# Attention in strips of 32 columns but for the scores, with values at each step, projections over five steps and the quantised units moved out of the last pair

## What was changed

The values, projections, output projection, bias product, selection and units use strips: each 128-column matmul is four matmuls of 32 columns with the same moving operand, on four column tiles. The scores keep their two tiles of 64 rows. The values of a step are issued at that step from the fourth key tile on, the denominators at every second step as before. A projection's eight contraction chunks are spread 2, 1, 2, 1, 2 over five steps (three of them before: 3, 3, 2), an output tile's eight over four steps (before: 4 and 4 over two). A unit is added at the last step of every 32, so that all 96 are done within the first seven pairs; the low-rank factors stand in zeroed tiles of 128 rows, loaded layer by layer, and the scaled weights no longer go through one shared buffer. The first MLP layer pair's second weight load is issued in the last pair, and GpSimd's additions of the bias to the residual stand in one loop.

```diff
 
+FIRST_CUTS = (0, 2, 5, 6, 6, 8)
+CUTS = (0, 2, 3, 5, 6, 8)
+OUT_CUTS = (0, 2, 4, 6, 8)
+ONE = (0, 8)
+
+
 def plan_last():
 
-
-    uses = [(5, 1, "SEL", 0), (6, 3, "OB", 0), (9, 1, "L", 0), (10, 3, "OB", 1)]
-    uses += [(n, 1, "L", 0) for n in (13, 16, 19, 22, 25)] + [(29, 3, "L", 0)]
+    uses = [(0, "OB", 0, FIRST_CUTS), (5, "SEL", 0, ONE), (6, "OB", 1, CUTS)]
     for q in range(1, 4):
         s0 = 32 * q
         if q > 1:
-            uses.append((s0 + 2, 3, "O", 0))
-        uses.append((s0 + 5, 1, "SEL", 0))
+            uses.append((s0, "O", 0, OUT_CUTS))
+        uses.append((s0 + 5, "SEL", 0, ONE))
         if q > 1:
-            uses.append((s0 + 6, 3, "O", 0))
-        uses.append((s0 + 9, 1, "L", 0))
-        for i, n in enumerate((10, 14, 18, 22, 26)):
-            uses.append((s0 + n, 3, "O", 0))
-            if i < (4, 3, 2)[q - 1]:
-                uses.append((s0 + n + 3, 1, "L", 0))
+            uses.append((s0 + 6, "O", 0, OUT_CUTS))
+            uses.append((s0 + 10, "O", 0, OUT_CUTS))
+        for n in (10, 14, 18, 22, 26)[q > 1:]:
+            uses.append((s0 + n, "O", 0, OUT_CUTS))
     return uses
 
 
@@ -61,12 +63,13 @@
         for b in range(5):
             if big:
                 kind, arg = big.pop(0)
-                uses.append((s0 + 6 * b, 5, kind, arg))
+                uses.append((s0 + 6 * b, kind, arg, FIRST_CUTS if b == 0 else CUTS))
             if b == 0:
                 if p > 0 or q > 0:
-                    uses.append((s0 + 5, 1, "SEL", 0))
+                    uses.append((s0 + 5, "SEL", 0, ONE))
...
+                uses.append((s0 + 5 + 6 * b, SINGLE[q][b - 1], 0, ONE))
+        uses.append((s0 + 31, "L", 0, ONE))
     return uses
...
-        for (s, ns, kind, arg) in plan_pair(p):
+        for (s, kind, arg, cuts) in plan_pair(p):
             if kind == "L":
+                if unit == 96:
+                    continue
                 arg = unit
...
+            def whole(t, dst, lhs, rhs, start, stop):
+
+                return t.matmul(dst, lhs, rhs, start=start, stop=stop)
+
+            def strips(t, dst, lhs, rhs, start, stop):
+
+                for i in range(4):
+                    ins = t.matmul(dst[32 * i:32 * i + 32, :], lhs[:, 32 * i:32 * i + 32], rhs,
+                                   start=start, stop=stop, tile_position=(0, 32 * i))
+                return ins
...
-                    last = t.matmul(
-                        bank[:, j * 256:j * 256 + 256],
+                    last = mm(
+                        t, bank[:, j * 256:j * 256 + 256],
                         XT[:, c * T + tok:c * T + tok + 128],
                         wvb[:, (p % 2) * 2048 + c * 256:(p % 2) * 2048 + c * 256 + 256],
-                        start=(c == 0), stop=(c == 7))
+                        c == 0, c == 7)
                 else:
                     w0 = (p % 2) * 2048 + (0 if kind == "Q" else 1024) + m * 128
-                    last = t.matmul(
-                        bank, wqk[:, w0:w0 + 128],
+                    last = mm(
+                        t, bank, wqk[:, w0:w0 + 128],
                         XT[:, m * T + arg * 512:m * T + arg * 512 + 512],
-                        start=(m == 0), stop=(m == 7))
+                        m == 0, m == 7)
...
                 prep = sb(e2, "prep", [128, 8192], BF16)
-                lab = prep[:, 0:2048]
                 qc = prep[:, 2048:3072]
                 sc = prep[:, 3072:5120].bitcast(F32)
-                tS = prep[:, 5120:6144].bitcast(F32)
                 Wf = prep[:, 6144:8192].bitcast(F32)
+                lb1 = sb(e2, "lb1", [128, 1024], BF16)
+                la = (prep[:, 0:1024], prep[:, 5120:6144])
+                lb = (prep[:, 1024:2048], lb1[:, :])
...
-                        t.wait_ge(exp_done, j + 1)
                         v0 = ((p // 2) % 2) * 8192 + kt * 256 + (p % 2) * 128
                         b0 = (j % NPB) * 1024
-                        t.matmul(ps_o[0:64, :], vb[:, v0:v0 + 64], pp[:, b0:b0 + 512],
-                                 start=(kt == 0), stop=(kt == 31), tile_position=(0, 0))
-                        t.matmul(ps_o[64:128, :], vb[:, v0 + 64:v0 + 128],
-                                 pp[:, b0 + 512:b0 + 1024],
-                                 start=(kt == 0), stop=(kt == 31), tile_position=(0, 64))
-                        if kt % 2 == 1:
-                            if kt == 1 and j > 1:
-                                t.wait_ge(d_ev, j // 32)
-                            a0 = ((j - 1) % NPB) * 1024
-                            for i, c0 in enumerate((a0, a0 + 512, b0, b0 + 512)):
-                                ins = t.matmul(ps_d[32 * i:32 * i + 32, :], ones32,
-                                               pp[:, c0:c0 + 512], start=(kt == 1),
-                                               stop=(kt == 31), tile_position=(0, 32 * i))
-                            ins.then_inc(pd_done, 1)
-
-                    def select(u):
+                        for i in range(4):
+                            h0 = b0 + (i // 2) * 512
+                            t.matmul(ps_o[32 * i:32 * i + 32, :],
+                                     vb[:, v0 + 32 * i:v0 + 32 * i + 32], pp[:, h0:h0 + 512],
+                                     start=(kt == 0), stop=(kt == 31), tile_position=(0, 32 * i))
+
+                    def den(j):
+
+                        kt = j % 32
+                        if kt == 1 and j > 1:
+                            t.wait_ge(d_ev, j // 32)
+                        a0, b0 = ((j - 1) % NPB) * 1024, (j % NPB) * 1024
+                        for i, c0 in enumerate((a0, a0 + 512, b0, b0 + 512)):
+                            ins = t.matmul(ps_d[32 * i:32 * i + 32, :], ones32,
+                                           pp[:, c0:c0 + 512], start=(kt == 1),
+                                           stop=(kt == 31), tile_position=(0, 32 * i))
+                        ins.then_inc(pd_done, 1)
+
+                    def select(mm, u):
...
+                    def bias_mm(u, half, f0, f1):
+
+                        if f0 == 0:
+                            t.wait_ge(wo_ld, 64)
+                            t.wait_ge(bvb_done, 1)
+                            t.wait_ge(aux_free, u - 1)
+                        for f in range(f0, f1):
+                            ins = strips(t, xbank(u), bvb[:, f:f + 1].broadcast_to([128, 128]),
+                                         wo[:, f * 1024 + half * 512:
+                                            f * 1024 + half * 512 + 512], f == 0, f == 7)
+                        if f1 == 8 and f0 < 8:
+                            ins.then_inc(aux_full, 1)
+
+                    def out_mm(mm, u, i, f0, f1):
 
                         tb, g, half = i // 8, i // 2, i % 2
                         if f0 == 0:
...
+                                     f == 0, f == 7)
                         if f1 == 8:
                             ins.then_inc(aux_full, 1)
 
                     def lora(u, unit):
                         ci, half = unit // 2, unit % 2
                         i, c = ci // 8, ci % 8
-                        r = 32 * (i % 4)
-                        t.wait_ge(lab_ld, 32 if i < 4 else 64)
+                        t.wait_ge(lab_ld[i % 2], 32 * (i // 2 + 1))
                         t.wait_ge(aux_free, u - 1)
-                        t.matmul(xbank(u), lab[r:r + 32, c * 128:(c + 1) * 128],
-                                 lab[r:r + 32, 1024 + half * 512:1536 + half * 512],
-                                 start=True, stop=True, tile_position=(r, 0)
-                                 ).then_inc(aux_full, 1)
+                        strips(t, xbank(u), la[i % 2][:, c * 128:(c + 1) * 128],
+                               lb[i % 2][:, half * 512:half * 512 + 512], True, True
+                               ).then_inc(aux_full, 1)
...
                             j, kt = p * 128 + n, n % 32
                             if j + 2 < NS:
                                 scores(j + 2)
+                            else:
+                                t.wait_ge(exp_done, j + 1)
 
 
                             if kt == 2:
                                 pv(j - 2)
                                 pv(j - 1)
-                            elif kt % 2 == 1 and kt > 1:
+                                den(j - 1)
+                            elif kt == 3:
                                 pv(j - 1)
                                 pv(j)
+                                den(j)
+                            elif kt > 3:
+                                pv(j)
+                                if kt % 2 == 1:
+                                    den(j)
                             row = use_at(p, n)
                             if row is None:
                                 continue
-                            s0, ns, kind, arg, u = row
+                            s0, ns, kind, arg, u, cuts = row
```

(113 more changed lines are left out.)

12 lines of the change are left out of this document (removed).

## The computation

```python
x = x + attn(layernorm(x))            # 16 heads of 64, rotary, softmax(q k / 8) v, Wo, biases
x = x + ffn(layernorm(x))

def ffn(x):                           # three blocks
    h = x
    for blk in range(3):
        y = qlora_linear(h, 2 * blk)
        y = gelu(layernorm(y) * gamma + beta)
        h = qlora_linear(y, 2 * blk + 1) + h
    return h

def qlora_linear(x, i):
    w = (q[i] / 7.5 - 1.0) * repeat(scale[i], 16, axis=1)
    return x @ w.T + bias[i] + (x @ la[i].T) @ lb[i].T
```

## Where the time went without the edit

| | |
|---|---|
| median of 3 runs | 1808.1 us (1806.57 to 1808.25) |
| span of the profiled execution, slowest core | 1803.8 us (the others from 1792.1 us) |
| median core of the dies | 1796.0 us and 1799.0 us, granted clock 0.978 and 0.976 |
| TensorE busy | 1652.2 us, 92% of the span, 10754 matmuls |
| ScalarE busy | 1425.0 us, 79% |
| VectorE busy | 889.4 us, 49% |
| GpSimd busy | 166.9 us, 9% |
| bytes moved by DMA | 172.51 MB |

### Profiler output for the unedited kernel

How to read it: one execution, slowest core, us unless ns; L and a number is a source line. 1 busy time by engine, 2 the same in 40 slices (tenths; PEclk the granted TensorE clock), 3 DMA queues, 4 the chain that set the end, 5 groups by cost and what they waited for, 6 DMA issues and landing times.

```text
span 1803.8 us, 32772 instructions; the slowest of 8 cores (1792.1 to 1803.8 us)
## 1 busy us (share of the span) xinstructions
PE 1652.2 (92%) x10754; PEld 615.7 (34%) x10754; DVE 889.4 (49%) x1447; ACT 1425.0 (79%) x1457; POOL 166.9 (9%) x205
## 2 busy tenths in 40 slices
PE   1667999999999999999999999886998899999999
PEld 1443233223223323323322332221223444445444
DVE  4563663653454465465355356543567544353353
ACT  4455999999999999999999999996886386585570
POOL 0010000000000000000000010002322202103200
PEclk9878999999999999999999999997999899999999
DMA  9435222221421331222131162168345906519923
GB/s 251 140 87 94 70 56 47 71 60 28 95 59 36 76 73 41 54 71 66 29 83 48 33 118 70 37 171 238 96 121 160 208 36 129 117 47 170 220 67 152
DMA packets 76062, 172.51 MB, mean 96 GB/s; under 512 B 9472, under 2 KB 29312, under 8 KB 74880
## 3 DMA queue, kind: packets, MB, share of 16 engines
q1 hardware_dynamic: 50112, 115.11, 20.3%
q0 software_dynamic: 25792, 55.32, 18.5%
HBM read 146.54 MB, written 33.03 MB: 100 GB/s over the span
## 4 chain that ended last, share of the span: by engine, by line
PE 76%; ACT 6%; DMA 4%; issue 3%; DVE 1%; DVEq 1%; ACTq 1%; SPq 0%
PE ps_m L1010 15%; PE ps_m L1026 13%; PE ps_m L896 9%; PE ps_m L865 9%; PE ps_x L283 9%; PE ps_m L1036 8%; ACT pp L1182 5%; PE ps_x L276 5%; DMA prep<-sT_in 2%; PE ps_x L1076 2%; DMA x2scr<-XT 2%; PE ps_x L1089 2%; PE ps_m L879 1%; PE ps_x L770 1%; PE ps_x L1045 1%
## 5 line engine op out<-in xcount | busy, mean ns | idle before, releaser
L1182 ACT ACTIVATE pp<-ps_m,biasM 128x1024 bf16<-128x1024 f32 x1024 | 1097.0, 1114 | 113.8 <-PE ps_m L1013 89.5
L1010 PE MATMUL ps_m<-qb,kb 64*128 64x512 bf16 x1024 | 395.5, 389 | 39.8 <-ACT pp L1182 35.5
L1013 PE MATMUL ps_m<-qb,kb 64*128 64x512 bf16 x1024 | 397.6, 391 | 0.0
L1026 PE MATMUL ps_m<-pp,vb 128*64 128x512 bf16 x1024 | 321.2, 395 | 5.6 <-DVE oraw L1214 5.5
L1028 PE MATMUL ps_m<-pp,vb 128*64 128x512 bf16 x1024 | 321.3, 396 | 0.0
L1010 PEld LDWEIGHTS ps_m<-qb,kb 64*128 64x128 bf16 x1024 | 94.3, 93 | 335.3 <-issue 334.4
L1036 PE MATMUL ps_m<-pp,mats 128*32 128x512 bf16 x2048 | 206.5, 393 | 0.0
L283 PE MATMUL ps_x<-XT,wqk 128*128 128x512 bf16 x712 | 203.6, 391 | 0.7 <-issue 0.7
L896 PE MATMUL ps_m<-prep,vb 128*128 128x512 bf16 x768 | 173.7, 384 | 0.2
L302 DVE TENSOR_SCALAR raw<-ps_x,cols 128x512 bf16<-128x512 f32 x89 | 66.7, 750 | 187.7 <-PE ps_x L283 187.7
L1501 POOL DMA_DIRECT2D prep<-qwT_in x96 | 51.2, 534 | 1099.7 <-DVE prep L1283 1098.5
(11 more groups left out here) (132 smaller groups left out, 1718.3 us busy)
## 6 DMA issues: line engine op xcount, KB each, us to landing
prep<-sT_in SPq DMA_DIRECT2D x96, 256.0 KB
XT<-rows_in POOLq DMA_DIRECT2D x48, 512.0 KB, 8.8
xt<-x_in SPq DMA_DIRECT2D x32, 512.0 KB, 5.2
swb<-raw SPq DMA_DIRECT2D x192, 64.0 KB, 2.0
prep<-qwT_in POOLq DMA_DIRECT2D x96, 128.0 KB, 4.4
w_bf<-wout SPq DMA_DIRECT2D x48, 256.0 KB, 4.6
XT<-x_in SPq DMA_DIRECT2D x16, 512.0 KB, 13.5
x2scr<-XT SPq DMA_DIRECT2D x16, 512.0 KB, 5.0
```

The source lines that it names most:

```text
L1010: t.matmul(ps_s[:, o0:o0 + 512], kb[0:64, k0:k0 + 128], qb_[0:64, q0:q0 + 512], start=True, stop=True, tile_position=(0, 0))
L1013: t.matmul(ps_s[:, o0 + 512:o0 + 1024], kb[64:128, k0:k0 + 128], qb_[64:128, q0:q0 + 512], start=True, stop=True, tile_position=(64, 0)).t ...
L1026: t.matmul(ps_o[0:64, :], vb[:, v0:v0 + 64], pp[:, b0:b0 + 512], start=(kt == 0), stop=(kt == 31), tile_position=(0, 0))
L1182: s.activation(pp[:, (j % NPB) * 1024:(j % NPB) * 1024 + 1024], ps_s[:, (j % 2) * 1024:(j % 2) * 1024 + 1024], AF.Exp, bias=biasM[:, p % 2 ...
```

## Expected

The prediction took TensorE to bound attention. From 1808 us it took off 36 for the first seven pairs, 6 for the last pair's form changes and 22 for its wait for scales: 1744 us, range 1702 to 1795.

## Measured

The edit saved 5.0% of the run time.

The changed kernel takes 1719.5 us (median of 5 runs, 1715.1 us the lowest) where the one before takes 1808.1 us; the ratio is 0.9499, with a 95% interval of 0.9481 to 0.9518. Two of the five runs fell in a slower state of the chip, with the cores of one die or of both at a lower granted clock; the ratio goes by the other three (1715.1, 1716.8 and 1719.5 us).

What follows compares the result with a forecast made beforehand.

Steps and rivals of the forecast that it cites:

- TensorE is the limit, ScalarE is not: Attention steps: TensorE takes 1.16 us a step, ScalarE needs 1.00, so up to 0.16 us a step can be saved.
- Joints: Attention steps: each change of tile form costs TensorE 0.07 to 0.1 us; fewer changes save about 0.065 us a step.
- Strips would give back 0.03 us a step: Projection sets in attention: if strips take 0.24 us a set, not 0.213, 1.33 sets a step lose 0.03 us.
- The last pair: Last attention pair: no units left, so the 18.38 us wait for scales goes, 22 with smaller ones; fewer form changes, 6.
- The stage behind attention would be unchanged: MLP stage after attention: claimed to stay as it was, with no time gained or lost.
- The feared way to the slow side: Mainly 256-column value projections: four loads and matmuls start too slowly, 95 us over 896 steps, about 1881 us; slower: chance 0.11.

## Review

### Why the time fell by more than was predicted

The kernel went from 1808.1 to 1719.5 us, 88.6 us less, where 64 us less (1744 us, range 1702 to 1795) were predicted. The main cause is what the prediction named first: TensorE bounds attention, and it lost about 0.1 us at each change of tile form. Making the values alone into four strips of 32 columns, so that they have the form of the denominators, took the kernel before from 1807.5 to 1761.9 us, 45.5 us against the whole change's 88.6. The joint that went can be seen: from the values of one step over those of the next to the denominators 0.44 us pass in place of 0.55.

- **TensorE is the limit, ScalarE is not.** Held. ScalarE was measured at 1.00 us a step where nothing holds it; the steps went from 1.16 to 1.10 us, most of them to 1.08, so ScalarE still has room, though its exponentials of 1.11 us each make it look 98% busy between 400 and 1000 us. It has that room only in part of the steps: 206 of 896 starts are 1.00 us behind the one before, at ScalarE's own pace, and 302 were in the kernel before.
- **Joints: about 0.065 us a step would be saved.** Held in mechanism, with a size that was a little too large. By the starts of the exponentials in the fourth pair, six steps with fillers take 6.50 us in the changed kernel (12 joints), 6.58 with strips for the values alone (13), 7.14 with the changed kernel's projections, output tiles and units whole again (18) and 6.94 before (16): 0.08 us for the one joint more, 0.64 for the six and 0.44 for the four, 0.08 to 0.11 us each, the last with three times the 0.02 us by which two pairs of 64-column tiles stood further apart. With all strips but the old cadence (values of two steps together at every second step, projections in bursts) the seven pairs fell by 48.0 us, 0.054 us a step in place of 0.065. The prediction also gave the merit to everything but the scores in strips, where the values' strips bring most of it: alone they shorten the seven pairs by 45.6 us, the whole change by 55.5. The strips of projections and units are what makes values at every step affordable: with that cadence but these matmuls whole the kernel took 1785.6 us.
- **Strips would give back 0.03 us a step, because a set would take the 0.24 us of a pair of 64-column tiles, not 0.213.** This is the step that failed. Sets of strips follow each other in 0.22 to 0.23 us, and two of them with the way back to the scores take 0.53 us, as two whole matmuls do with 0.54. Nothing was given back, and the seven pairs fell by 55.5 us where 36 had been summed. Without that charge, 0.065 us over 896 steps would have been 58; that this comes so near is partly luck, as the joints were charged too high and the even load, 7.5 us, was in no term. Rounding hid part of the charge: 0.065 less 0.03 is 0.035 us a step, 31 us, and 0.04 was used.
- **The last pair: 22 us for the wait for scales, 6 for joints.** Sized about right: 32.2 us against 28. Moving the units alone took the last pair from 175.6 to 157.1 us, 18.5 us, but with GpSimd's additions in one block, which held a VectorE multiplication for 7.3 us on every core; the changed kernel's cores with such a hold are 4.7 to 6.3 us slower than the others, so the units' term is worth about 24 us by estimate. The units cost the seven pairs 2.2 us. The reading behind the 22 us was not exact, though: scores did not stop for the 18.38 us of the longest load. On the profiled core the longest times from one exponential's start to the next were 7.5 and 7.4 us there, and TensorE's granted clock was 0.66 and 0.74 from 1220 to 1260 us, which no term names. For joints and even load about 8 of the 32.2 us are left by the same estimate, a little more than the 6. The even load is about 0.4 us of that: on cores without a long hold the last pair took 143.2 to 143.4 us in the changed kernel and 143.7 to 143.8 with all strips and the old cadence.
- **The stage behind attention would be unchanged.** Missed by 4.5 us. The second weight load of the MLP had run beside the first stores there and is now issued in the last pair. With that load alone put back the stage took 424.9 us, from 421.2, in one run.
- **The feared way to the slow side, that TensorE can't start four loads and four matmuls in the time of one.** Didn't happen, even at 256 columns, where four matmuls and their four loads took 0.11 us.
- **Even load of the steps.** Not in the prediction, and the strongest rival afterwards. With the old cadence and all strips the seven pairs took 989.8 us in place of 982.3: it is worth 7.5 us.
- **Something was given back that no term had.** The additions of the residual bias now run as one block of 37 us on GpSimd, and a multiplication of VectorE falls into it on all eight cores. On five it takes 1.08 to 1.11 us, on three 8.04 to 8.08 us in place of 0.69, with the output projection waiting. Those cores' last pair took 148.1 to 149.5 us against 143.2 to 143.4. With the additions spaced four steps apart no core was over 144.6 us, and the kernel took 1711.2 us (ratio to before 0.9472, against 0.9499).

What stays open: what decides on which cores the multiplication is held long, since it falls into the block at the same place on all eight; why strips for the values alone, with the units still there, shortened the last pair by only 2.5 us; and what the low-rank factors loaded layer by layer and the separate buffers for the scaled weights bring, since no run has them alone.

### What to carry to other kernels

Where TensorE is the limit, as it was here, write down the tile form of each group of matmuls in the order of issue and count the changes: each cost about 0.1 us here, half of a 512-column matmul, and shows as no idle time. A group that fills the array already could be brought to its neighbour's form at no cost here, since four strips with the same moving operand run side by side (0.22 us for the set); begin with the group whose neighbours already have that form. Before work of an engine is gathered into one block, look which instructions of the other engines will fall into it.

### What the runs showed of the hardware

**A change of tile form.** From one matmul or set of 512 columns to the next of the same form 0.22 to 0.24 us pass, to one of another form 0.31 to 0.34 us, for all forms that stand next to each other in these kernels (64x128, 128x64, 128x32 and 128x128, rows by columns of the array). The Trainium skill, TensorEngine Tiling (Array Packing), Key Properties, says that changing the tiling mode, not just the tile, drains TensorE. By that rule the trace agrees, with 0.08 to 0.11 us for each change.

**Strips start fast enough at 256 columns.** Timeline of TensorE in the changed kernel, value projections:

```profile
700.53 0.61 PE L288 MATMUL ps_x<-wvb,XT 128*32 128x256 bf16 x16
701.08 0.39 PE L1031 MATMUL ps_m<-qb,kb 64*128 64x512 bf16 x1
```

Sixteen matmuls, each with its weight load, and the joint behind them take 0.55 us; with 0.11 for the joint that is 0.11 us for four matmuls and four loads.

**Overlapping ScalarE instructions hide its room.** The exponentials of the changed kernel, 400 to 1000 us (count, busy us, mean ns, idle before):

```profile
L1203 ACT ACTIVATE pp<-ps_m,biasM 128x1024 bf16<-128x1024 f32 x546 | 585.7, 1114 | 13.2 <-PE ps_m L1034 11.4 <-issue 1.4
```

They are 98% of the window at 1.10 us a step, and yet starts 1.00 us apart are seen in the kernel before (1200.13 and 1201.13 us): each lasts 0.11 us beyond the next one's possible start, so the busy share says nothing of the last 10%.

**GpSimd can hold VectorE for more than one instruction, but need not.** The multiplication reads two operands in SBUF and begins 0.54 to 0.59 us before the end of a GpSimd addition, 2.3 us each and back to back, on all eight cores of the changed kernel. On five cores it ended 0.55 us behind that addition, and the next addition took 2.8 us in place of 2.35. On the other three, three more additions ran first, to the end of the block, and it took 8.04 to 8.08 us. With the additions spaced, by pauses of 0.8 to 3.5 us behind the first three, the longest took 1.24 to 1.34 us. The Trainium skill, SBUF — State Buffer, "SBUF: two separate sides", says that the two engines share a pair of ports under an exclusive lock, which whichever starts first holds for its whole instruction, for VectorE instructions with two SBUF inputs too. By that rule the trace agrees on the five cores; on the other three the multiplication lost to additions that started after it, so there the measurement goes against it.
